# Row maxima in two pieces with six heads of the last unit ahead, attention scores between the output matmuls, and three-plus-three key stack copies issued by ScalarE

## The chip, the cores and the metric

The kernel runs on one core of one Trainium2 chip. The metric is device time in microseconds (us), from one launch; three runs of the kernel before gave 255.14, 258.35 and 257.46 us, median 257.46. Engines are named as the profile names them: PE is TensorE, DVE is VectorE, ACT is ScalarE, POOL is GpSimd, and SPq is the part of SyncE that issues DMAs. PSUM has eight banks of 512 float32 columns (`PB[:, bank, :]`).

## The reference, cut to what matters

There are two layers on `x` of shape (2, 512, 128). Layer 0 is a modulated linear map followed by an eight-head attention over 512 positions of depth 16; layer 1 is a modulated linear map, an attention among 16 heads *within each row* (called the mixture here, since it mixes the heads of one position), and a mixture of experts with eight experts of 512 hidden units:

```python
attn = softmax(einsum('bhqd,bhkd->bhqk', q, k) * scale)      # layer 0, 8 heads
x = x + pad(attn @ v, then o_w by blocks) + y                # y: modulated linear map of x
kx = modulated_linear(x, s, k...).reshape(B, N, 16, 8)       # layer 1: q = k = v = kx
A = softmax(einsum('bnhd,bnjd->bnhj', kx, kx) / sqrt(8))
x2 = modulated_linear(A @ kx, s, o...)
gate = softmax(x2 @ Wg + bg); keep the top two, normalised, as combine_w
out = x + sum_e combine_w[e] * (gelu(x2 @ W1[e] + b1[e]) @ W2[e] + b2[e])
```

The softmax of layer 0 subtracts the row maximum, so a row's maximum over 512 keys has to be known before its exponentials are taken.

## The kernel before, in words

The 1,024 rows are cut into four *units* of 256 rows (u = 0 to 3; units 0 and 1 are batch 0, 2 and 3 batch 1). Every unit passes three stages: attention (index v), mixture and gate (index c), experts (index u). Units 0 and 1 do their attention ahead of a loop over u; in the loop, pass u does the experts of unit u, the mixture of unit c = u + 1 and the attention of unit v = u + 2. So passes 0 and 1 have all three stages, pass 2 has experts and mixture, and pass 3 experts alone.

Each engine has its own instruction stream, written out by hand in the order in which it executes; semaphores join the streams. An engine that waits holds all that stands behind it in its stream. Nothing is scheduled by a planner.

One pass of the loop on PE has three parts, and the change and the prediction speak of each:

- **The maxima part.** `up` (L576 to L578) computes the hidden layer of experts 0 to 3, in eight halves of six matmuls; ACT takes GELU from two PSUM banks (`gelus`, L870). Between the halves stand `max_scores` (L462): for each of the eight heads of unit v, two matmuls of 512 columns into two alternating banks, from which DVE takes the row maximum (`row_max`, L1024). At the end DVE splits the maxima into three bf16 parts (`minus_max`, L1031 to L1034), PE transposes them (`max_rows`, L469), ACT copies them (L791) and SP copies them by DMA into three further rows of the query stack (L281). So the second set of scores comes out with the maximum already subtracted. `combine_rows` and `start_output` (L557 to L565) start the output of the pass.
- **The score part.** `down` (L596) is the output matmul of an expert, in two calls of eight matmuls each (one for each 128 rows). Between the calls stand `prob_scores` (L480): 16 half-heads of unit v, two matmuls each, into two alternating banks; ACT takes the exponential of each (`probs`, L802).
- **The tail.** `values` (L490, attention times values, in two groups of heads), `up` of experts 5 to 7, `down` of experts 4 to 7, and small matmuls for the attention's normalisation (`denominators` L501, `reciprocals` L510), its output projection (`attn_out` L520), the keys of the mixture (`keys` L531), and the mixture's way back (`mix_back` L538, `mix_out` L544, `gate_scores` L550).

DVE in the meantime works through the mixture of unit c, called the mixture chain here: `key_sums` (L1070, with one product on POOL, L220), `mix_scores`, `mix_sums`, `mix_values` (L1096), `mix_value_sums` (L1109), `mix_normalise` (L1115), with the weighted sums of experts 0 to 3 (`add_expert`, L1176) in between, and the gate (`gating`).

Ahead of the first maximum stands the stack of queries and keys: q and k are split into three bf16 parts each (`heads` on ACT, L783, the high part; `low_parts` on DVE, L983 to L985, the others), and 24 DMAs of 128 KB, all issued by SP (`stack`, L273), put the parts in six-fold rows. PE's first `max_scores` waits for the twelve of batch 0 (`qst_ld0`, `kst_ld0`) and for the low parts of both batches (`kparts_ok`).

## Time and profile before

| | before |
|---|---|
| runs | 255.14, 257.46 (median), 258.35 us |
| the profiled execution | 255.85 us, of which the span of the trace is 253.9 us |
| busy share of the span | PE 88%, PE weight load 72%, DVE 66%, ACT 55%, POOL 16% |
| chain that ended last | PE 53%, DVE 26%, ACT 11%, issue 4%, DMA 2%, SP's queue 2% |
| granted TensorE clock | 1.000 over the span |

The profile holds one execution. The busy share of an engine is an average over stages with different limits, and matmuls are pipelined, so that a busy PE is not PE at its peak: the same 16 instructions of `down` are counted busy for some 1.95 us and follow each other in 1.79 us. The chain of waits, followed back from the end, tells which engine's work set the time at each moment.

### The profile page before, as it was taken

How to read it: one execution, taken by the hardware profiler on the slowest of the kernel's cores; microseconds unless marked ns; L12 is line 12 of the kernel's file. 1: busy time of each engine (PE TensorE's matmuls, PEld its weight loads, DVE VectorE, ACT ScalarE, POOL GpSimd, SP SyncE). 2: the span in 40 equal slices, each digit the busy share in tenths (PEclk: the TensorE clock that was granted, in tenths of full speed). 3: DMA queues.
4: the chain of work that ended last, by engine and by line, in shares of the span. 5: the costliest groups of instructions: out<-in, count | busy, mean ns of one | idle time of the engine just before them, and what ended most of it. 6: DMA issues, size and time to landing. Idle time of an engine off the chain costs nothing.

```text
span 253.9 us, 4517 instructions
## 1 busy us (share of the span) xinstructions
PE 223.7 (88%) x1779; PEld 182.4 (72%) x1779; DVE 166.7 (66%) x342; ACT 138.5 (55%) x290; POOL 40.9 (16%) x33
## 2 busy tenths in 40 slices
PE   2998777899988888978999889789999997999994
PEld 2488654347866666955799569558997996979994
DVE  1576889865789789939723999397249897520122
ACT  2138601852671375596875555968758863685420
POOL 7510077500500004000015200000152000000000
PEclk9999999999999999999999999999999999999999
DMA  6931771350000000000000000000000000000000
GB/s 159 385 139 47 204 204 45 117 217 2 3 1 3 0 0 3 2 0 4 0 3 0 21 3 3 0 3 0 3 0 25 0 0 3 0 22 3 0 3 21
DMA packets 6946, 10.43 MB, mean 41 GB/s; under 512 B 838, under 2 KB 6158, under 8 KB 6670
## 3 DMA queue, kind: packets, MB, share of 16 engines
q1 hardware_dynamic: 6926, 10.15, 12.6%
q8 instruction: 14, 0.23, 0.4%
q14 instruction: 6, 0.05, 0.1%
HBM read 6.43 MB, written 0.52 MB: 27 GB/s over the span
## 4 chain that ended last, share of the span: by engine, by line
PE 53%; DVE 26%; ACT 11%; issue 4%; DMA 2%; SPq 2%; POOL 1%; DVEq 0%; ACTq 0%; POOLq 0%
PE PB L596 18%; DVE nmax L1024 11%; PE PB L576 5%; PE PB L490 4%; ACT hT L870 4%; PE PB L578 3%; DVE weighted L1109 3%; PE PB L577 3%; ACT pT L802 3%; PE PB L480 3%; DVE weighted L1096 3%; PE PB L462 2%; SPq L273 2%; POOL early L220 1%; PE PB L395 1%
## 5 line engine op out<-in xcount | busy, mean ns | idle before, releaser
L870 ACT ACTIVATE hT<-PB,early_in 128x256 f32<-128x256 f32 x128 | 51.0, 474 | 29.8 <-PE PB L578 29.6
L596 PE MATMUL PB<-w,hT 128*128 128x128 f32 x512 | 63.5, 277 | 0.2 <-DVE xT L1176 0.2
L596 PEld LDWEIGHTS PB<-w,hT 128*128 128x128 f32 x512 | 60.1, 192 | 1.2 <-issue 0.4
L1024 DVE TENSOR_REDUCE nmax<-PB 128x1 f32<-128x512 f32 x64 | 40.1, 684 | 9.9 <-PE PB L462 9.6
L576 PE MATMUL PB<-x2h,w1h 128*128 128x256 f32 x128 | 41.0, 320 | 1.9 <-ACT hT L870 1.1
L802 ACT ACTIVATE pT<-PB 128x512 f32<-128x512 f32 x64 | 35.1, 595 | 13.2 <-PE PB L480 12.9
L1176 DVE SCALAR_TENSOR_TENSOR xT<-PB,comb,xT 128x128 f32<-128x128 f32 x48 | 14.6, 346 | 33.9 <-PE PB L596 33.6
L577 PE MATMUL PB<-x2l,w1h 128*128 128x256 f32 x128 | 35.7, 279 | 0.0
L578 PE MATMUL PB<-x2h,w1l 128*128 128x256 f32 x128 | 35.7, 279 | 0.0
L576 PEld LDWEIGHTS PB<-x2h,w1h 128*128 128x128 f32 x128 | 24.2, 189 | 5.7 <-ACT hT L870 3.4
L417 PE MATMUL PB<-ones 128*128 128x128 f32 x170 | 25.4, 278 | 0.9 <-DVE parts L985 0.9
L577 PEld LDWEIGHTS PB<-x2l,w1h 128*128 128x128 f32 x128 | 24.1, 189 | 0.3
L417 PEld LDWEIGHTS PB<-ones 128*128 128x128 f32 x170 | 22.7, 192 | 2.1 <-DVE parts L985 1.3
L578 PEld LDWEIGHTS PB<-x2h,w1l 128*128 128x128 f32 x128 | 24.1, 188 | 0.0
L220 POOL TENSOR_TENSOR early<-early 128x1152 f32<-128x1152 f32 x4 | 11.4, 2859 | 45.5 <-DVE early L1059 45.3
L348 POOL TENSOR_TENSOR xT<-xT,parts 128x256 f32<-128x256 f32 x8 | 5.8, 730 | 79.3 <-ACT parts L860 79.3
L1096 DVE TENSOR_TENSOR weighted<-early 128x2048 f32<-128x2048 f32 x8 | 18.2, 2288 | 0.1
L1109 DVE TENSOR_TENSOR weighted<-weighted 128x2048 f32<-128x2048 f32 (+2 forms) x12 | 16.8, 1402 | 0.4
L490 PE MATMUL PB<-pT,vaug 128*32 128x256 f32 x256 | 15.5, 382 | 0.5 <-ACT early L822 0.5
L480 PE MATMUL PB<-qst,kst 99*128 99x256 bf16 x64 | 11.1, 274 | 5.0 <-ACT pT L802 4.9
L462 PE MATMUL PB<-hT 96*128 96x512 bf16 x32 | 11.7, 385 | 4.2 <-DVE nmax L1024 1.8
L462 PE MATMUL PB<-kst,qst 96*128 96x512 bf16 x32 | 11.0, 386 | 2.9 <-DVE nmax L1024 2.7
(146 smaller groups left out, 281.7 us busy)
## 6 DMA issues: line engine op xcount, KB each, us to landing
pT<-in_w SPq DMA_DIRECT2D x1, 2048.0 KB, 10.6
w<-in_w SPq DMA_DIRECT2D x1, 2048.0 KB
hT<-parts SPq DMA_DIRECT2D x12, 128.0 KB, 2.6
qst<-parts SPq DMA_DIRECT2D x6, 128.0 KB, 2.4
kst<-parts SPq DMA_DIRECT2D x6, 128.0 KB, 2.4
late_in<-in_late SPq DMA_DIRECT2D x1, 718.0 KB, 7.0
pT<-in_cut SPq DMA_DIRECT2D x3, 192.0 KB, 6.5
xT<-in_xT SPq DMA_DIRECT2D x2, 256.0 KB, 4.3
```

Source lines behind the costliest of these rows:

```text
L417: mm(PB[:, bank, 0:P], ones[:, :], ones[:, :], start=True, stop=True)
L462: mm(PB[:, MAXB + n % 2, :], QST[u // HALVES][0:STACK, h, queries(u, i)], KST[u // HALVES][0:STACK, h, :], start=True, stop=True).then_inc ...
L490: last = mm(PB[PAD * hh:PAD * (hh + 1), SMALL, 0:UT], vaug[:, b * NT + kt, g * GROUP + hh, :], pT[:, g, hh, kt, :], start=(kt == 0), stop= ...
L576: mm(here, w1h[:, e, cut], x2h[:, :], start=True, stop=False)
L577: mm(here, w1h[:, e, cut], x2l[:, :], start=False, stop=False)
L578: last = mm(here, w1l[:, e, cut], x2h[:, :], start=False, stop=True)
L596: last = mm(PB[:, OUTB[e], t * P:(t + 1) * P], hT[:, k % RING, f, t * P:(t + 1) * P], w2[:, e, f, :], start=(f == 0), stop=(f == FT - 1))
L802: go(pT[:, h // GROUP, h % GROUP, 2 * half:2 * half + 2, :], PB[:, PROBB + n % 2, :].rearrange("p (k t) -> p k t", k=2), ACT.Exp, scale=SC ...
L870: go(hT[:, k % RING, f, :], PB[:, HIDB + f // 2, (f % 2) * UT:(f % 2 + 1) * UT], ACT.Gelu_apprx_tanh, bias=early_in[:, EARLY["b1"]][:, e * ...
L1024: v_.tensor_reduce(nmax[:, u, i, h:h + 1], PB[:, MAXB + n % 2, :], AX.X, ALU.max, negate=True).then_inc(s["smax_red"], 1)
L1096: last = v_.tensor_tensor(weighted[:, t, :, :].rearrange("p r (h d) -> p r h d", d=DH1), weights, window(t, [[DH1, H1], [DH1, H1], [1, DH1 ...
L1109: link(v_.tensor_tensor(weighted[:, :, 0:n, :], weighted[:, :, 0:n, :], weighted[:, :, n:2 * n, :], ALU.add))
```

## The change

The change has three parts.

**Key stack copies.** The six DMAs of the keys of batch 0 are issued by ACT (`key_stack`); SP keeps the six of the queries, then waits for the key copies before it issues the stacks of batch 1. On ACT the copies stand around the copy of batch 1's query projection (`heads(1, 0, 5)`), and the copy of batch 1's key projection (`heads(1, 1, 7)`) now comes behind the second three copies and the first conversion of expert weights (`round_w1(0)`).

**Maxima.** The maxima of units 2 and 3 are split and transposed in two pieces of four heads each (`PIECES`). The first six heads of unit 3 have their maxima taken in the tail of pass 0 instead of in pass 1 (`next_max`), in banks that are free there (`max_psum`). In pass 1 two heads are left.

**Scores.** In passes 0 and 1 the 16 half-heads stand in pairs between the eight `down` calls of experts 0 to 3, with `up` of expert 4 in the middle; its GELU stands behind the exponentials on ACT. `values` comes in one piece, its second group into another bank (`value_bank`). The small steps of the tail are in another order on PE, ACT and DVE. On DVE, `mix_values` and the adds alternate otherwise, the row maxima of unit 3 stand between `denominators` and `gating`, and `first_residual(1)` stands a few steps earlier ahead of the loop. POOL's key product waits for the gate of the same pass (`comb_ok`). The stores of units 0 and 1 stand behind all pieces of the maxima on SP.

Passes 2 and 3 keep their order. Each stream has as many instructions of each kind as before, apart from two more pieces of maxima (four small DVE instructions, one transposition, one copy and two DMAs for each).

The first place is ACT's stream at the head of the kernel (`parts` are the high parts of the projections, `w1h` the converted expert weights). Before:

```order
L777 ACTIVATE early<-early,early_in 128x512 x2
L783 ACTIVATE parts<-PB,early_in 128x512 x2
L877 ACTIVATE w1h<-pT 128x1024
L783 ACTIVATE parts<-PB,early_in 128x512 x2
L877 ACTIVATE w1h<-pT 128x1024 x3
L852 ACT_TABLE_LOAD
```

and with the change:

```order
L832 ACTIVATE early<-early,early_in 128x512 x2
L838 ACTIVATE parts<-PB,early_in 128x512 x2
L939 DMA hT<-parts 16x8x512 x3
L838 ACTIVATE parts<-PB,early_in 128x512
L939 DMA hT<-parts 16x8x512 x3
L932 ACTIVATE w1h<-pT 128x1024
L838 ACTIVATE parts<-PB,early_in 128x512
L932 ACTIVATE w1h<-pT 128x1024 x3
L907 ACT_TABLE_LOAD
```

The last of the four high parts has moved behind six DMAs and a conversion.

The second place is PE's stream in the score part of pass 0 (`w,hT` is `down`, `qst,kst` the scores, `identb,nparts` the transposition of maxima). Before, from the last matmul of `up` for expert 4 on:

```order
L578 MATMUL PB<-x2h,w1l 128x256
L596 MATMUL PB<-w,hT 128x128 x8
L480 MATMUL PB<-qst,kst 128x256 x8
L596 MATMUL PB<-w,hT 128x128 x4
L480 MATMUL PB<-qst,kst 128x256 x6
```

and with the change, from the start of the part on:

```order
L584 MATMUL PB<-b,combT 128x128
L615 MATMUL PB<-w,hT 128x128 x4
L499 MATMUL PB<-qst,kst 128x256 x4
L488 MATMUL PB<-identb,nparts 24x128
L615 MATMUL PB<-w,hT 128x128 x4
L499 MATMUL PB<-qst,kst 128x256 x4
```

Two half-heads follow each `down` call where before three or four did (before, the first two calls had none).

The third place is DVE's stream at the end of the mixture chain of pass 0 (`rec` is `denominators`, `parts<-early,PB` is `normalise`, `y` is `first_residual`, the last row of each is `take_keys`). Before:

```order
L1115 TENSOR_TENSOR early<-mixr,srec 128x256
L1041 RECIPROCAL rec<-PB 128x16
L1125 TENSOR_TENSOR glog<-PB,late_in 128x16
L1128 TENSOR_REDUCE gmax<-glog 128x2
L1129 TENSOR_TENSOR gsub<-glog,gmax 128x16
L1046 TENSOR_TENSOR parts<-early,PB 128x512
L1053 SCALAR_TENSOR_TENSOR y<-PB,early_in,xy 128x128 x2
L1059 TENSOR_TENSOR early<-PB,late_in 128x512
```

and with the change:

```order
L1186 TENSOR_TENSOR early<-mixr,srec 128x256
L1112 RECIPROCAL rec<-PB 128x16
L1095 TENSOR_REDUCE nmax<-PB 128x1 x8
L1117 TENSOR_TENSOR parts<-early,PB 128x512
L1102 CAST nparts<-nmax 128x2x4
L1103 TENSOR_TENSOR nmres<-nmax,nparts 128x2x4
L1104 CAST nparts<-nmres 128x2x4
L1105 TENSOR_TENSOR nparts<-nmres,nparts 128x2x4
L1124 SCALAR_TENSOR_TENSOR y<-PB,early_in,xy 128x128 x2
L1095 TENSOR_REDUCE nmax<-PB 128x1 x2
L1130 TENSOR_TENSOR early<-PB,late_in 128x512
```

Ten of the twelve row maxima that moved out of pass 1 stand in these rows; the other two follow behind `gate_logits`.

The diff, cut to its core:

```diff
-        PIECES = [(0, slice(0, GROUP)), (0, slice(GROUP, H0))] + [(u, slice(0, H0)) for u in range(1, U)]
+        HALF_HEADS = (slice(0, GROUP), slice(GROUP, H0))
+        PIECES = [(0, heads) for heads in HALF_HEADS] + [(1, slice(0, H0))] + [(u, heads) for u in range(2, U) for heads in HALF_HEADS]
+        PIECE_BANK = (SMALL, SMALL, OUTB[1], OUTB[0], SMALL, PROBB + 1, SMALL)
+        def pieces_of(v):
+            return 2 * v - 1, 2 * v
...
+        def value_bank(u, g):
+            return MAXB if u >= 2 and g else SMALL
+        def max_psum(u, h, i):
+            n = (u * H0 + h) * TU + i
+            return PB[:, (MAXB if u < U - 1 or h >= GROUP + 2 else PROBB if h < GROUP else HIDB) + n % 2, :]
...  # SP
-            for b in range(B):
-                for high in (True, False):
-                    stack(b, 0, high)
-                    stack(b, 1, high)
+            stack(0, 0, True)
+            stack(0, 0, False)
+            sp.wait_ge(s["kst_ld0"], 16 * PARTS)
+            for high in (True, False):
+                stack(1, 0, high)
+                stack(1, 1, high)
...
-            for u in range(2, U):
-                minus_max(u + 1)
-                store(u - 2)
+            for n in range(3, 7):
+                minus_max(n)
+            store(0)
+            store(1)
...  # POOL, second_key_products
+                    pool.wait_ge(s["comb_ok"], c)
...  # PE, maxima part
-                if u and v is not None:
+                pe.wait_ge(s["x2_split"], u + 1)
+                if u == 1:
                     pe.wait_ge(s["glog_ok"], u + 1)
                     free_output(u * E - 3)
-                    max_scores(v, 0)
-                pe.wait_ge(s["x2_split"], u + 1)
+                    pe.wait_ge(s["smax_red"], ((U - 1) * H0 + GROUP + 2) * TU)
...
+                        if u == 0 and i == 4:
+                            max_rows(3)
+                        if u == 1 and i == 5:
+                            pe.wait_ge(s["K2_ok"], v)
+                            max_rows(6)
...
-                        elif u and v is not None and i < 2 * RING - 1:
-                            max_scores(v, i + 1)
+                        if u == 1 and i in (0, 2):
+                            max_scores(v, 6 + i // 2)
...  # PE, score part and tail of passes 0 and 1
+                    down(u, 0, 0)
+                    pe.wait_ge(s["K2_ok"], v)
+                    pe.wait_ge(s["init_ok"], u + 1)
+                    pe.wait_ge(s[f"nm_ld{one}"], 16 * TU)
+                    prob_scores(v, range(0, 2))
+                    if u == 0:
+                        max_rows(two)
+                    down(u, 0, 1)
+                    prob_scores(v, range(2, 4))
...  # and so on in pairs; up(u, RING) ahead of down(u, 2, 0)
+                    values(v, 0)
+                    values(v, 1)
+                    up(u, RING + 1)
+                    denominators(v)
+                    next_max(0)
+                    down(u, RING, 0)
+                    up(u, RING + 2)
+                    next_max(1)
+                    down(u, RING, 1)
+                    next_max(2)
+                    up(u, RING + 3)
+                    next_max(3)
+                    reciprocals(v)
+                    mix_back(c)
+                    down(u, RING + 1, 0)
+                    attn_out(v)
+                    down(u, RING + 1, 1)
+                    mix_out(c)
+                    if v + 1 < U:
+                        pe.wait_ge(s["gelu_ok"], (u + 1) * E * FT)
+                    next_max(4)
+                    keys(v)
+                    down(u, RING + 2, 0)
+                    gate_scores(c)
+                    next_max(5)
+                    down(u, RING + 2, 1)
...  # ACT
+            def key_stack(high):
+                act.wait_ge(s["khi_ok" if high else "kparts_ok"], 1)
+                for g, part in enumerate(K_PARTS):
+                    if (part == 0) == high:
+                        act.dma_start(KST[0][g:STACK:PARTS, :, :], parts[:, 0, 1, part, :]).then_inc(s["kst_ld0"], 16)
...
             heads(0, 1, 1)
+            key_stack(True)
+            heads(1, 0, 5)
+            key_stack(False)
             round_w1(0)
-            heads(1, 0, 5)
             heads(1, 1, 7)
...
-                gelus(u, RING)
-                if v is not None:
-                    probs(v, range(0, 6))
+                    probs(v, range(0, 2))
+                    if u == 0:
+                        max_rows(pieces_of(v)[1])
+                    probs(v, range(2, 8))
                     mix_exp(c)
-                    probs(v, range(6, 2 * H0))
+                    probs(v, range(8, 2 * H0))
+                    gelus(u, RING)
                     take_values(v, 0)
...  # DVE, passes 0 and 1
+                    if u:
+                        row_max(v, range(6, H0))
+                        minus_max(6)
+                    else:
+                        row_max(v, range(5, H0))
+                        minus_max(4)
                     key_sums(c)
...
+                    denominators(v)
+                    if v + 1 < U:
+                        row_max(v + 1, range(0, GROUP))
+                    normalise(v)
+                    if v + 1 < U:
+                        minus_max(5)
+                    first_residual(v)
```

## Rows read from the trace of the kernel before

**Rows 1.** Stages: busy us (count) of PE, PEld, DVE, ACT, POOL; clock; DMA.

```profile
88.30:102.50 14.20, 12.54 (x79) 9.55 (x79) 12.96 (x40) 8.47 (x20) 2.58 (x1) 1.00 0.00 1
102.50:118.90 16.40, 13.88 (x114) 11.32 (x117) 11.88 (x19) 12.16 (x23) 0.00 (x0) 1.00 0.01 2
118.90:138.60 19.70, 19.55 (x197) 17.05 (x197) 9.44 (x14) 13.76 (x32) 3.50 (x5) 1.00 0.00 1
138.60:153.00 14.40, 12.34 (x74) 8.83 (x72) 13.29 (x38) 7.58 (x19) 2.68 (x2) 1.00 0.04 10
153.00:169.40 16.40, 13.88 (x113) 11.30 (x113) 11.90 (x19) 12.12 (x23) 0.00 (x0) 1.00 0.01 2
169.40:189.20 19.80, 19.65 (x194) 16.88 (x193) 10.17 (x19) 13.77 (x31) 3.22 (x5) 1.00 0.00 1
```

**Rows 2.** Chain of waits, passes 0 and 1: start us, us, what.

```profile
150.44 0.49 PE PB L462 x2
...
157.84 1.28 ACT L802
...
162.87 0.89 PE PB L596 x8
163.76 0.23 PE PB L480 x2
...
169.45 1.86 PE PB L490 x32
...
172.88 1.86 PE PB L490 x32
```

**Rows 3.** Timeline of ACT, score part of pass 1: start us, us, instruction, [idle before <-releaser].

```profile
166.21 1.68 ACT L802 ACTIVATE pT<-PB 128x512 f32<-128x512 f32 x3 [0.52 <-PE PB L480]
```

**Rows 4.** Timeline of DVE, end of the maxima part of pass 1.

```profile
150.71 1.29 DVE L1024 TENSOR_REDUCE nmax<-PB 128x1 f32<-128x512 f32 x2 [0.23 <-PE PB L462]
152.04 0.17 DVE L1031 CAST nparts<-nmax 128x16 bf16<-128x16 f32 x1
...
152.88 1.36 DVE L220 TENSOR_TENSOR early<-early 128x1152 f32<-128x1152 f32 x1
```

**Rows 5.** Timeline of PE, pass 2: first hidden-layer matmul and first output matmul.

```profile
189.18 0.37 PE L576 MATMUL PB<-x2h,w1h 128*128 128x256 f32 x1
...
198.16 2.05 PE L596 MATMUL PB<-w,hT 128*128 128x128 f32 x16
```

**Rows 6.** Timeline of DVE, the mixture chain of pass 0.

```profile
102.33 1.36 DVE L220 TENSOR_TENSOR early<-early 128x1152 f32<-128x1152 f32 x1
...
113.32 0.61 DVE L1176 SCALAR_TENSOR_TENSOR xT<-PB,comb,xT 128x128 f32<-128x128 f32 x2 [3.80 <-PE PB L596]
...
125.32 0.42 DVE L1115 TENSOR_TENSOR early<-mixr,srec 128x256 f32<-128x256 f32 x1
```

**Rows 7.** Line L273, SP's stack copies: ns minimum, median, maximum; first and last start us.

```profile
L273 SPq DMA_DIRECT2D hT<-parts x12: 598/609/1066, 22.1 to 29.8; - x12
```

**Rows 8.** Chain of waits at the head of the kernel: the last stack copy's landing.

```profile
29.81 2.42 DMA hT<-parts
```

**Rows 9.** Timelines of ACT and DVE at the head of the kernel.

```profile
22.31 0.69 ACT L783 ACTIVATE parts<-PB,early_in 128x512 bf16<-128x512 f32 x1 [0.20 <-PE PB L431]
22.90 1.05 ACT L877 ACTIVATE w1h<-pT 128x1024 fp32r<-128x1024 f32 x1
23.85 1.26 ACT L783 ACTIVATE parts<-PB,early_in 128x512 bf16<-128x512 f32 x2
...
25.24 0.69 DVE L985 TENSOR_TENSOR parts<-weighted,parts 128x512 bf16<-128x512 f32 x1
...
27.69 0.75 DVE L983 SCALAR_TENSOR_TENSOR weighted<-PB,early_in,parts 128x512 f32<-128x512 f32 x1
...
29.55 1.28 DVE L1003 TENSOR_TENSOR vaug<-PB,late_in 128x512 f32<-128x512 f32 x2
32.78 4.92 DVE L1024 TENSOR_REDUCE nmax<-PB 128x1 f32<-128x512 f32 x8 [1.95 <-PE PB L462]
```

More of the change, by code:

```diff
@@ L1214, in _ @@
             row_max(2, range(2, 3))
+            first_residual(1)
             gate_probs(0)
@@ new lines, in _ @@
+                    first_residual(v)
+                    if v + 1 < U:
+                        row_max(v + 1, range(4, 5))
+                    take_keys(v)
+                    gate_logits(c)
+                    if v + 1 < U:
+                        row_max(v + 1, range(5, 6))
+                    gating(c)
+                else:
+                    if c is not None:
+                        key_sums(c)
+                        mix_scores(c)
+                        mix_sums(c)
+                        mix_values(c, 0)
```

190 lines of the change are left out of this document (84 added, 106 removed).

## The prediction

> **What bounds the kernel now.** I read the table of stages first, then the chain of waits through one pass, then the timelines of the engine that the chain names.
>
> The stages [rows 1] are the maxima part, the score part and the tail of pass 0, and the same three of pass 1. In both tails PE is busy for all but 0.15 us, so they go at PE's pace. In the other four stages PE is not the limit: it is busy for 12.54 of 14.20, 13.88 of 16.40, 12.34 of 14.40 and 13.88 of 16.40 us, and busy time flatters it. In the maxima parts DVE is busy for 12.96 of 14.20 and 13.29 of 14.40 us: the row maxima go by pairs of 1.29 us [rows 4] with the gate's small steps between them, and PE waits for banks. In the score parts the pace is a round of PE and ACT: three exponentials take 1.68 us and ACT then idles 0.52 us [rows 3], because PE runs one `down` call (0.89 us [rows 2]) before it gives the next scores; PE in turn waits for the third score's bank. Neither engine is full. How far a maxima part could fall is seen in pass 2, which has no maxima: from its first hidden-layer matmul to its first output matmul 198.16 − 189.18 = 8.98 us [rows 5], against 14.4 us in pass 1.
>
> **Head of the kernel.** Before, SP issues twelve copies at about 0.61 us, with a gap some 0.65 [rows 7]; the last is issued at 29.81 and lands 2.42 us later [rows 8], and the first row maximum starts at 32.78 [rows 9]. No row shows what a DMA issue costs on ACT. From below I take nothing, from above 1.07 us, SP's longest; I use 0.65, since SP's rows are the nearest.
>
> ACT ends the key projection's high part at 23.0, issues three copies until 24.95, copies batch 1's query part (0.6) until 25.55, and waits for the low parts of the keys, which DVE ends at 25.93 [rows 9]. Three more issues end at 27.9; the last lands at 27.25 + 2.42 = 29.7. That is 2.5 us earlier than before. But behind them in ACT's stream stand a conversion (0.95 net) and batch 1's key part (0.65), until 29.5; before, that key part was done at 25.1. DVE's low parts of it, which started at 27.69, start at 29.5, and with their 1.86 us (27.69 to 29.55) and the value tiles (1.28 us) DVE is free for the first row maximum at 32.65. Gain: 0.1, booked as 0. With free issues the same sum gives 25.95 + 1.6 + 3.14 = 30.7, a gain of 2.1 us; with 1.07 us it is a loss of 2.0 us. The Trainium skill (DMA: Bandwidth & Descriptors, section "Issuing engines are not separate DMA queues") says that starting DMAs from several engines saves only the initiating time, which is usually small beside the transfer. Here the row speaks against "small": twelve issues are over 7 us beside a landing of 2.42. By the rule the copies' term of the sum is 0; by the row alone it would be −2.5.
>
> **Pass 0, maxima part: +0.8.** The same twelve row maxima and gate steps stand on DVE, which paces it. The split into two pieces adds four small instructions, 152.88 − 152.04 = 0.84 us [rows 4]. `first_residual` only changes its place. First output matmul at 103.3.
>
> **Score parts: −3.4 and −3.5.** A round is now one `down` call and two half-heads: 0.89 + 2 × 0.23 = 1.35 us on PE [rows 2] against 2 × 0.56 = 1.12 us on ACT [rows 3], so PE paces it. The second score of a round needs the bank of the second of the round before: its exponential ends about 1.55 us after that round began, where PE comes to it after 1.58; so next to no wait. Eight rounds give 10.8 us, `up` of expert 4 1.57 (from 169.45 + 1.86 to 172.88 [rows 2]), a transposition 0.2, and 0.4 for the first rounds, in which ACT is still loading its table (1.28 us [rows 2]): 13.0 us in place of 16.4, and 12.9 in pass 1, which has no transposition. The GELU of expert 4, now behind the exponentials, costs ACT 1.28 + 1.57 us beside the two `values` of 1.86 us each: covered. SP's copies for the second piece are wanted four rounds after the first, some 5 us beside less than 3 for two issues and a landing: covered.
>
> **Pass 0, tail: +3.3.** The 19.7 us of before [rows 1] stay, as the same matmuls stand in another order. Six heads of maxima are added at 0.49 us [rows 2], 2.9 us, and a transposition. What decides is DVE. Its mixture chain took 125.74 − 102.33 = 23.4 us, of which 3.80 was a wait for PE [rows 6]; that wait goes, since the adds now stand where their experts are ready. So the chain takes 19.9 us and ends at 103.1 + 19.9 = 123.0. PE reaches the second of the six heads after 103.3 + 13.0 + 3.8 (`values`) + 3 × 1.6 (two `up`, `denominators` with the first head, counted as one) + 0.9 = 125.8; DVE has then done both maxima of the first head (123.3 + 1.29 = 124.6). Later heads go by pairs of 1.29 us beside 1.4 to 2 us of PE work. One short wait is left: the eighth row maximum and `normalise` (0.7) before `attn_out`, about 0.3 us. Queued behind DVE's row maxima are `normalise`, `first_residual` and `take_keys`; PE waits for each, and each comes with less than 0.3 us to spare. The gate stands last on DVE. Its steps are what pass 1's maxima part holds beside 16 maxima and the split, 14.4 − 10.3 − 0.8 = 3.3 us [rows 1, 4]; about half of it falls into pass 1, where it is wanted only at the sixth half, 5 us on. POOL's product, which waits for it, is wanted later still.
>
> **Pass 1, maxima part: −5.2.** Two heads are left. PE needs the 8.98 us of pass 2 [rows 5] and the two heads, part of which fit where PE waits for GELU: 9.2 us in place of 14.4. DVE has half the gate (1.7), four maxima (2.6) and the split (0.8) to do, 5.1 us from the start of the pass; PE's transposition is due behind five halves and two heads, at about 5.8.
>
> **Pass 1, tail: 0.** 19.8 us, at PE's pace; DVE's chain ends some 5 us before `mix_back`.
>
> Passes 2 and 3 are unchanged: in pass 2 the mixture's exponential stands on ACT behind the GELU of the first four experts, so an earlier key tile does not help.
>
> **Sum:** 0 + 0.8 − 3.4 + 3.3 − 5.2 − 3.5 + 0 = −8.0 us. Against the profiled execution, 255.85 − 8.0 = 247.85, say **247.8 us**. The median of the runs shown lies 1.6 above that execution and the lowest 0.7 below it.
>
> **Rivals.**
>
> *Head gains* (chance 0.18): ACT issues cheaply, the first maximum comes up to 2.1 us earlier: 245.8. For it: ACT's rows show no issue. Against: SP's rows do.
>
> *VectorE late in pass 0* (0.11): the mixture chain takes its old 23.4 us, because the adds or the exponential on ACT hold it as before. It ends at 126.5, the first head's maxima at 128.1, and PE waits 2.3 us and a little more behind: 250.5. For it: the 3.80 us wait was for an add. Against: that add moved behind `mix_values`.
>
> *The scores are not interleaved in effect* (0.11): ACT keeps its 0.52 us of idle time in every round, which then lasts 2 × 0.56 + 0.52 = 1.64, not 1.35; 16 rounds cost 4.6 us: 252.4. For it: that is the round trip seen now [rows 3]. Against: it arose as the third score of a group waited for the first one's bank, and no group has a third now.
>
> *Both* (0.06): 255, no change that shows.
>
> *Slower, by ScalarE's queue* (0.04): an issue on ACT holds the stream far longer than on SP. With x us for each, the first row maximum starts at 28.35 + 6x (both groups of three in series with the two copies, the conversion and DVE's 3.14 us), so it is 6x − 4.4 us later than now. Above x = 2.1 this eats the 8.0 us, above 3.2 the kernel is slower by over 2%. SP's longest of twelve is 1.07 us, so little speaks for it.
>
> **Chances and range.** The forecast has 0.50. About 2% (5.1 us) is what a measurement of this kernel can tell from no change, so faster means below 252.3. Faster: forecast, cheap issues, VectorE late, and a third of the score rival: 0.83. Within 2%: the rest of the score rival and both together: 0.13. Slower: 0.04. The range goes from 244.0 (cheap issues, and 1.8 us of pass 1's maxima part and the tails better than booked) to 252.3 (the score rival, or VectorE late with the median 1.6 above the profiled run).
>
> **What would show it.** In the trace after: the first row maximum near 32.7, with the stack's landing near 29.7; pass 0 about 0.7 us longer than its 50.3 us, but with twelve more row maxima; pass 1 about 42 in place of 50.6 us; rounds of the score parts near 1.4 us with PE idle under 0.1 us in each; the mixture chain of pass 0 ending about 20 us after its start; passes 2 and 3 as long as before. The forecast is wrong if PE waits for row maxima for over 1 us in the tail of pass 0, if ACT idles 0.5 us a round, or if the batch 1 key part on ACT comes later than 30.

## The result and the profile after

The changed kernel runs in 248.77 us, the median of four executions (247.98 to 249.66), against 256.8 us (255.14 to 258.35) for the kernel before beside it. The ratio is 0.969, with a 95% interval of 0.962 to 0.976. It is faster. The forecast was 247.8 us.

The profiled execution took 248.65 us, 246.8 of it span; that of before took 255.85 with a span of 253.9. The spans differ by 7.1 us, and that is what the stages below add up to. The stages of after, to be held against [rows 1] (stretch in us from the span's start, its length, then busy us and count of PE, PEld, DVE, ACT and POOL, the granted clock, and the DMA share and GB/s):

```profile
89.40:105.86 16.46, 14.08 (x79) 10.56 (x80) 14.22 (x44) 8.59 (x21) 2.57 (x1) 0.90 0.01 1
105.86:118.54 12.68, 12.68 (x111) 11.27 (x110) 11.70 (x17) 10.05 (x19) 0.00 (x0) 1.00 0.01 2
118.54:140.56 22.02, 21.75 (x208) 18.34 (x208) 18.63 (x41) 15.60 (x36) 2.18 (x3) 1.00 0.00 1
140.56:150.51 9.95, 9.36 (x66) 7.71 (x65) 9.44 (x21) 7.55 (x20) 4.01 (x3) 1.00 0.01 4
150.51:163.24 12.73, 12.63 (x110) 11.27 (x110) 8.59 (x15) 9.91 (x18) 0.00 (x0) 1.00 0.04 12
163.24:182.13 18.89, 18.89 (x193) 16.86 (x193) 10.43 (x22) 14.39 (x32) 2.18 (x3) 1.00 0.00 1
```

| Stage | before, us | after, us | difference | predicted |
|---|---|---|---|---|
| head, up to pass 0 | 88.3 | 89.4 | +1.1 | 0 |
| pass 0, maxima part | 14.2 | 16.5 | +2.3 | +0.8 |
| pass 0, score part | 16.4 | 12.7 | −3.7 | −3.4 |
| pass 0, tail | 19.7 | 22.0 | +2.3 | +3.3 |
| pass 1, maxima part | 14.4 | 9.9 | −4.5 | −5.2 |
| pass 1, score part | 16.4 | 12.7 | −3.7 | −3.5 |
| pass 1, tail | 19.8 | 18.9 | −0.9 | 0 |
| passes 2 and 3, to the end | 64.7 | 64.7 | 0 | 0 |
| sum | | | −7.1 | −8.0 |

Two stages lost more than was booked, the head and the maxima part of pass 0, and pass 1's maxima part gained 0.7 us less. In the first row above the granted clock is 0.90, and it was 1.00 in every stage of [rows 1]. This was not expected. Shorter stretches of the same profile, in the same columns, show both places:

```profile
31.60:35.50 3.90, 3.87 (x16) 3.06 (x17) 2.50 (x5) 2.33 (x3) 0.92 (x1) 0.57 0.62 162
100.00:104.00 4.00, 3.92 (x18) 2.78 (x16) 2.94 (x6) 1.92 (x5) 2.25 (x1) 0.57 0.00 0
```

At 0.50 the clock is at 1.2 instead of 2.4 GHz, and these 4 us are mostly at that level. Ahead of each stands a wait of PE (timeline of PE: start us, us, line, operation, what, [idle before and what ended it]):

```profile
31.63 1.66 PE L436 MATMUL PB<-ones 128*128 128x128 f32 x8 [2.33 <-DVE parts L1056]
...
98.46 0.39 PE L481 MATMUL PB<-kst,qst 96*128 96x512 bf16 x1 [1.95 <-DVE nmax L1095]
...
101.47 0.41 PE L596 MATMUL PB<-x2l,w1h 128*128 128x256 f32 x1
```

The last row is a matmul that takes 0.28 us elsewhere. In the kernel before, PE's wait at the first place was 0.47 us and its longest at the second 0.81 us, and the clock stayed at 1.00 at both.

Where the first wait comes from is seen on ACT (ACTq is its queue of DMA issues) and then on DVE, to be held against [rows 9]:

```profile
23.12 1.96 ACTq L939 DMA_DIRECT2D hT<-parts  x3
25.12 0.69 ACT L838 ACTIVATE parts<-PB,early_in 128x512 bf16<-128x512 f32 x1 [2.04 <-issue]
26.05 1.87 ACTq L939 DMA_DIRECT2D hT<-parts  x3
27.97 1.06 ACT L932 ACTIVATE w1h<-pT 128x1024 fp32r<-128x1024 f32 x1 [2.16 <-issue]
28.93 0.67 ACT L838 ACTIVATE parts<-PB,early_in 128x512 bf16<-128x512 f32 x1
```

```profile
29.64 0.75 DVE L1054 SCALAR_TENSOR_TENSOR weighted<-PB,early_in,parts 128x512 f32<-128x512 f32 x1 [1.77 <-ACT parts L838]
...
31.49 1.28 DVE L1074 TENSOR_TENSOR vaug<-PB,late_in 128x512 f32<-128x512 f32 x2
33.76 1.29 DVE L1095 TENSOR_REDUCE nmax<-PB 128x1 f32<-128x512 f32 x2 [0.98 <-PE PB L481]
```

Three issues hold ACT's stream for 1.87 to 1.96 us, 0.62 to 0.65 us each. The key part of batch 1 is done at 29.6 instead of 25.1, 4.5 us late, DVE's low parts of it start at 29.64 instead of 27.69, and PE, which waits for them, stands idle for 2.33 us. Then it runs four fill matmuls, at 1.2 GHz for a part of them, before it reaches the first scores. (A fill is a matmul of ones whose result nobody reads; `fill`, L436, is in the kernel before too. The profile counts two matmuls for each fill, so these four are the x8 of the row at 31.63.) The first row maximum starts at 33.76; it started at 32.78.

The second wait has its cause in the order on DVE. The first piece's split (four small steps, 95.24 to 96.02) now stands in the middle of the maxima part, and eight small steps of the gate stand right behind it (96.05 to 97.68). For 2.5 us DVE gives no row maximum, and PE has no other work in its order there. The gate's steps stood at this place before too, behind `first_residual(1)`, and DVE gave no row maximum for 2.1 us (93.58 to 95.67). But PE then had two shorter waits, the first for `first_residual`'s `y`, with a half of `up` between them:

```profile
94.15 0.71 PE L531 MATMUL PB<-wk,y 128*128 128x128 f32 x4 [0.81 <-DVE y L1053]
...
96.42 0.39 PE L462 MATMUL PB<-kst,qst 96*128 96x512 bf16 x1 [0.44 <-DVE nmax L1024]
```

In the changed kernel `y` is ready earlier, so PE does not stop for it and comes to the row maxima sooner: 0.81 + 0.44 and the split's 0.8 make 2.05 us, and one wait of 1.95 is what is left. So the wait is longer by the split, and it is in one piece because `first_residual(1)` moved. This is read from the rows; no run put `first_residual(1)` back.

### The profile page after: what moved, and what is told of

The parts are those of the page before. It is cut to its first block, busy times and chain, and to the rows that moved or that the text cites. A ratio compares the mean times of both kernels' runs of the same rounds, so it can differ in the third digit from the quotient of the medians.

```text
span 246.8 us, 4538 instructions
## 1 busy us (share of the span) xinstructions
PE 222.6 (90%) x1781; PEld 184.5 (75%) x1781; DVE 168.6 (68%) x350; ACT 137.6 (56%) x292; POOL 42.0 (17%) x33
## 4 chain that ended last, share of the span: by engine, by line
PE 55%; DVE 29%; ACT 8%; issue 4%; POOL 1%; DMA 1%; ACTq 1%; DVEq 0%; POOLq 0%
PE PB L615 16%; DVE nmax L1095 10%; PE PB L595 5%; PE PB L509 4%; PE PB L596 4%; PE PB L597 4%; PE PB L499 3%; DVE weighted L1180 3%; PE PB L481 3%; DVE weighted L1167 3%; PE PB L436 2%; ACT hT L925 2%; POOL early L220 1%; PE PB L414 1%; PE PB L584 1%
## 5 line engine op out<-in xcount | busy, mean ns | idle before, releaser
L925 ACT ACTIVATE hT<-PB,early_in 128x256 f32<-128x256 f32 x128 | 50.7, 474 | 27.9 <-PE PB L597 27.7
L615 PE MATMUL PB<-w,hT 128*128 128x128 f32 x512 | 64.9, 277 | 0.2 <-DVE xT L1247 0.2
L595 PEld LDWEIGHTS PB<-x2h,w1h 128*128 128x128 f32 x128 | 24.5, 192 | 5.8 <-ACT hT L925 4.1
L436 PE MATMUL PB<-ones 128*128 128x128 f32 x170 | 26.3, 285 | 2.8 <-DVE parts L1056 2.8
L436 PEld LDWEIGHTS PB<-ones 128*128 128x128 f32 x170 | 23.7, 199 | 4.2 <-DVE parts L1056 3.1
L596 PEld LDWEIGHTS PB<-x2l,w1h 128*128 128x128 f32 x128 | 24.6, 192 | 0.3
L220 POOL TENSOR_TENSOR early<-early 128x1152 f32<-128x1152 f32 x4 | 12.5, 3134 | 48.8 <-DVE early L1130 46.3
L481 PE MATMUL PB<-hT 96*128 96x512 bf16 x32 | 12.3, 414 | 2.4 <-DVE nmax L1095 2.0
L354 POOL TENSOR_TENSOR w1l<-pT,w1h 128x1024 fp32r<-128x1024 f32 x4 | 9.3, 2342 | 22.2 <-DVE nmax L1095 22.2
```

What stands on the lines that cost most here:

```text
L436: mm(PB[:, bank, 0:P], ones[:, :], ones[:, :], start=True, stop=True)
L481: mm(max_psum(u, h, i), QST[u // HALVES][0:STACK, h, queries(u, i)], KST[u // HALVES][0:STACK, h, :], start=True, stop=True).then_inc(s["s ...
L595: mm(here, w1h[:, e, cut], x2h[:, :], start=True, stop=False)
L596: mm(here, w1h[:, e, cut], x2l[:, :], start=False, stop=False)
L615: last = mm(PB[:, OUTB[e], t * P:(t + 1) * P], hT[:, k % RING, f, t * P:(t + 1) * P], w2[:, e, f, :], start=(f == 0), stop=(f == FT - 1))
L925: go(hT[:, k % RING, f, :], PB[:, HIDB + f // 2, (f % 2) * UT:(f % 2 + 1) * UT], ACT.Gelu_apprx_tanh, bias=early_in[:, EARLY["b1"]][:, e * ...
```

## The experiments

The kernel before ran 52 more times beside these experiments, and these runs say how much the clock is worth here. Eight with a mean granted clock of 1.00 took 255.3 to 256.0 us, 255.6 on average; 32 with 0.990 to 0.994 averaged 256.9; nine with 0.984 to 0.988 averaged 258.0; three with 0.978 averaged 259.0. So much of the spread from one execution to the next goes with the clock, at some 1.2 us for each 0.7% of it. All times below are medians, and all ratios are to the kernel before in the same runs.

### The order of scores

The score parts are put back into the old order: both pieces are waited for first, four scores, then half-heads with three scores between them, and the fifth expert's GELU ahead of the exponentials. The two pieces and the six heads ahead stay.

```diff
-                    prob_scores(v, range(0, 2))
...
-                    down(u, 0, 1)
-                    prob_scores(v, range(2, 4))
...
+                    up(u, RING)
+                    down(u, 1, 0)
+                    down(u, 1, 1)
...
+                    pe.wait_ge(s[f"nm_ld{two}"], 16 * TU)
+                    prob_scores(v, range(0, 4))
+                    for p, first in enumerate((4, 7, 10, 13)):
+                        down(u, 2 + p // TU, p % TU)
+                        prob_scores(v, range(first, first + 3))
```

> As the changed kernel, but both pieces are waited for before the first score, the scores of passes 0 and 1 stand in front of and between the output half-heads as in the kernel before, and ScalarE takes the hidden units of the fifth expert ahead of the exponentials. The theory that a round of score pairs and half-heads, 1.33 us, is set by the sum of what TensorE and ScalarE do when they stand grouped, and by TensorE alone when they alternate: the score parts grow from 12.7 us to about 16.4 in both passes, 256 us in all. The rival that the two pieces, not the order of scores, gave the gain: score parts grow by under 1.5 us each, at most 251.5.

Measured: 255.93 us (253.94 to 257.79), ratio 0.996 (0.993 to 1.000). Nearly all of the gain is gone. The score parts of this kernel, in the columns of the stages above, and a round on ACT:

```profile
104.94:121.28 16.34, 13.82 (x111) 11.26 (x110) 12.68 (x17) 12.09 (x23) 0.00 (x0) 1.00 0.01 2
...
153.29:169.27 15.98, 13.46 (x109) 11.10 (x109) 9.25 (x15) 11.82 (x22) 0.00 (x0) 1.00 0.03 9
```

```profile
113.72 1.08 ACT L849 ACTIVATE pT<-PB 128x512 f32<-128x512 f32 x2 [0.52 <-PE PB L499]
```

They are 3.7 and 3.3 us longer than those of the changed kernel, and ACT's 0.52 us of idle time of [rows 3] is back. In the changed kernel a pair of exponentials starts every 1.33 to 1.36 us and ACT waits 0.25 us for it, while PE is busy for 12.68 of 12.68 us:

```profile
115.72 1.09 ACT L857 ACTIVATE pT<-PB 128x512 f32<-128x512 f32 x2 [0.25 <-PE PB L499]
117.08 1.08 ACT L857 ACTIVATE pT<-PB 128x512 f32<-128x512 f32 x2 [0.27 <-PE PB L499]
```

So PE now sets the pace of a round. In the old order PE waits for no landing of a piece in either score part; it waits ten times for an exponential, 4.8 us in all. So it is the order that costs here, although both pieces are waited for, and the rival, that the pieces and not the order gave the gain, falls.

### Waiting for each piece by itself

The scores alternate as in the change, but the first one waits for both pieces.

```diff
+                    if u == 0:
+                        max_rows(two)
+                    pe.wait_ge(s[f"nm_ld{two}"], 16 * TU)
                     prob_scores(v, range(0, 2))
-                    if u == 0:
-                        max_rows(two)
...  # ACT: max_rows ahead of the first exponentials
```

> As the changed kernel with its interleaved scores, but the first score waits for the second piece of the maxima as well as for the first. The theory that two pieces hide the split, the transposition and the landing (2.4 us) of the second piece behind the first scores: pass 0's score part grows by about 2.5 us, pass 1's by 0 to 1 (its second piece holds two heads), 251.5 us. The rival that the second piece has landed by then in any case: 248.8.

Measured: 252.24 us (252.13 to 254.64), ratio 0.987 (0.980 to 0.994), wholly above the changed kernel's interval of 0.962 to 0.976. Pass 1's score part is 12.72 us, as in the change; pass 0's is 17.02. Its wait, and the clock behind it:

```profile
106.15 0.23 PE L488 MATMUL PB<-identb,nparts 128*24 128x128 bf16 x1
109.27 1.03 PE L499 MATMUL PB<-qst,kst 99*128 99x256 bf16 x4 [2.89 <-DMA qst<-nmT]
```

```profile
109.00:112.00 3.00, 2.73 (x13) 2.44 (x14) 0.00 (x0) 1.08 (x2) 0.00 (x0) 0.50 0.00 0
```

The wait for the second piece's landing was expected at 2.5 us and is 2.89. The remaining 1.4 or so of the 4.3 us come with some 3.4 us at 1.2 GHz behind it, which was not expected. Waiting for each piece by itself is worth 3.5 us here, in pass 0 alone.

### The six heads ahead

All eight heads of the last unit are taken in pass 1 again, in two pieces.

```diff
-                        if u == 1 and i in (0, 2):
-                            max_scores(v, 6 + i // 2)
+                        if u == 1 and i < 2 * RING - 1:
+                            max_scores(v, i + 1)
...
                     def next_max(h):
 
-                        if v + 1 < U:
-                            max_scores(v + 1, h)
+                        pass
...  # and so on DVE and ACT
```

> As the changed kernel (248.8 us median), but no head of the last unit is taken ahead in pass 0: its eight pairs of maxima stand in pass 1 again, in two pieces. The theory that the six heads ahead are work that TensorE pays for where it stands, at 0.49 us a pair, and that in pass 1's maxima part they stood on VectorE's row maxima: pass 0's tail shrinks from 22.0 us to about 19.2 (six pairs less), pass 1's maxima part grows from 9.95 us to about 14.4 (what it was before), so about +1.7 us, 250.5. The rival that the heads were hidden behind other work where they stood before, so that moving them was worth nothing: both parts change by the same 2.9 us, 248.8.

Measured: 252.23 us (249.07 to 253.0), ratio 0.978 (0.968 to 0.988). The interval overlaps that of the changed kernel (0.962 to 0.976), so the stages have to tell. Pass 0's tail, pass 1's maxima part, and a stretch within the latter:

```profile
118.40:137.28 18.88, 18.88 (x198) 17.08 (x197) 10.73 (x24) 14.71 (x33) 2.18 (x3) 1.00 0.00 1
137.28:154.11 16.83, 13.55 (x75) 10.22 (x74) 13.96 (x35) 8.26 (x23) 3.97 (x3) 0.90 0.01 2
141.00:144.00 3.00, 3.00 (x12) 2.45 (x13) 1.85 (x4) 0.84 (x2) 1.96 (x2) 0.50 0.00 0
```

The tail is 3.1 us shorter than the 22.0 of the changed kernel: six heads at 0.49 us [rows 2] are 2.9. The maxima part grows by 6.9 us instead of the 4.5 expected. It has the same split in its middle as pass 0, PE waits 1.99 us there (until 140.32), and the clock falls behind that too. So of the 3.5 us by which the medians differ, 1.4 are what was expected (4.5 less 3.1). Some 0.8 more are a term that the expectation left out, the second split on DVE, and the remaining 1.3 or so go with the clock: one execution of the four, at a clock of 0.993 instead of 0.973 to 0.979, took 249.07 us. No run takes these two apart.

### The head

Four kernels bear on the head: three are the changed kernel with an edit there, one is the kernel before with the new head. In the first the key copies go back to SP's queue.

```diff
...  # SP
+            for b in range(B):
+                for high in (True, False):
+                    stack(b, 0, high)
+                    stack(b, 1, high)
...  # ACT
-            key_stack(True)
+            round_w1(0)
             heads(1, 0, 5)
-            key_stack(False)
-            round_w1(0)
             heads(1, 1, 7)
```

> The changed kernel with its head undone: all stack copies are issued by SP again and ScalarE's stream at the head is as before; the loop stays changed. Theory (the head costs time: batch 1's key part stands behind three DMA issues and a conversion on ScalarE, PE idles 2.33 us for it and then runs at half clock): first row maximum at 32.8 us in place of 33.76, granted clock 1.00 there, total 1.0 us less, about 247.7. Rival (the copies on ScalarE's queue gain what they were moved for, and the loop's stages lost the missing us): total 1 to 2 us more, about 250.

Measured: 247.71 us (246.49 to 248.2), ratio 0.964 (0.958 to 0.970). The intervals of the two ratios overlap (0.962 to 0.976 for the changed kernel), so the times don't settle it; the traces show that the head is short again. PE's wait for the split is back at 0.47 us, the clock is 1.00 there, and the first row maximum starts at 32.80 and pass 0 at 88.29 us, where the kernel before has 32.78 and 88.28. In pass 0 the clock falls as it did:

```profile
31.00:36.00 5.00, 3.17 (x19) 2.13 (x19) 3.21 (x7) 0.00 (x0) 2.38 (x2) 1.00 0.77 201
98.00:102.00 4.00, 4.00 (x18) 3.24 (x19) 2.97 (x5) 1.08 (x3) 2.56 (x1) 0.57 0.00 0
```

The second keeps the copies on ACT, but puts batch 1's key part ahead of the second group of three, and the conversion of a weight behind it.

```diff
             key_stack(True)
             heads(1, 0, 5)
+            heads(1, 1, 7)
             key_stack(False)
             round_w1(0)
-            heads(1, 1, 7)
```

> The changed kernel with batch 1's key part ahead of the second three copies and of the conversion on ScalarE; the copies stay on ScalarE's queue. Theory (the copies land early enough, and only the key part behind them was late): key part done at 26.4 us in place of 29.6, VectorE free at 30.9, the last copy issued at 27.7 and landed at 30.6 to 31.3, first row maximum at 31.3 in place of 33.76, total 2.4 us less, about 246.3. Rival (copies from two queues land later, and the landing sets the start): first row maximum at 32.5 or later, total at most 1.2 us less.

Measured: 246.76 us (246.58 to 248.33), ratio 0.963 (0.957 to 0.969), which again overlaps that of the changed kernel. ACT, then DVE and PE:

```profile
25.02 1.27 ACT L838 ACTIVATE parts<-PB,early_in 128x512 bf16<-128x512 f32 x2 [2.03 <-issue]
25.95 1.87 ACTq L939 DMA_DIRECT2D hT<-parts  x3
```

```profile
29.54 1.28 DVE L1074 TENSOR_TENSOR vaug<-PB,late_in 128x512 f32<-128x512 f32 x2
32.12 2.48 DVE L1095 TENSOR_REDUCE nmax<-PB 128x1 f32<-128x512 f32 x4 [1.30 <-PE PB L481]
```

```profile
31.71 0.59 PE L481 MATMUL PB<-hT 96*128 96x512 bf16 x2 [0.87 <-DMA hT<-parts]
```

The key part is now done at 26.3, DVE is free at 30.8 as expected, but the first row maximum starts at 32.12 and not at 31.3: PE waits for the last landing. With copies issued from both queues a landing takes 3.6 us (the median of the profile's six on either queue) instead of 2.6 (the median of its twelve in the kernel before, of which [rows 8] shows the last, 2.42). Pass 0 starts at 87.61 us, 0.7 earlier than in the kernel before; three later kernels with this head have 87.3 to 88.0.

The third kernel is the kernel before with nothing but the head of the change: the key copies on ACT's queue and what stands behind them.

```diff
...  # SP as in the change
+            key_stack(True)
+            heads(1, 0, 5)
+            key_stack(False)
             round_w1(0)
-            heads(1, 0, 5)
             heads(1, 1, 7)
```

> The kernel before with the first key copies issued from ScalarE's queue as in the changed kernel, and nothing else. TensorE's wait for the split of the keys is 2.33 us instead of 0.47, the first row max stands at 33.2 (32.8 in the kernel before) and pass 0 starts at 88.7 to 88.8 (88.28) where the clock stays at 1.00, at 33.8 and 89.1 to 89.4 where it falls behind that wait: 0.4 to 1.1 us more, 257.0 to 257.7. The rival that the head's copies gain once the other parts of the change are away: 88.2 or less, 256.6.

Measured: 257.59 us (256.35 to 259.12), ratio 1.001 (0.996 to 1.005), so its time can't be told from that of the kernel before. Its profiled execution shows the mechanism at its worst: PE waits the same 2.33 us, the clock is then at 0.50 for more than 6 us, and pass 0 starts at 90.36, 2.1 us late.

```profile
31.00:37.50 6.50, 5.75 (x22) 4.47 (x23) 4.47 (x7) 3.04 (x4) 2.39 (x2) 0.50 0.60 160
```

The fourth is the changed kernel with ten more fill matmuls in the wait.

```diff
-            for ready, count in (("qparts_ok", 5), ("kparts_ok", 4)):
+            for ready, count in (("qparts_ok", 15), ("kparts_ok", 4)):
```

> As the changed kernel (248.8 us median), with ten more fill matmuls behind the split of the queries in the head, where TensorE waits 2.33 us for the split of the keys. Ten fills take 1.2 to 1.4 us (ten took 1.38 just ahead of them), so the wait falls to about 1. The theory that a TensorE without work is what the granted clock falls behind: it stays at 1.00 from 30 to 40 us, the first row max stands at 33.2 or 33.3, as in the two kernels with this head whose clock did not fall, and pass 0 starts at 88.7 rather than 89.1 to 89.4, about 0.6 less, 248.2 us. The rival that the clock falls there by other causes: 89.4, 248.8.

Measured: 247.62 us (247.45 to 248.61), ratio 0.963 (0.959 to 0.967). The added fills take twice what was expected, since the ten of 1.38 us that it went by are five in the code; so they fill the whole wait, and PE goes without a gap from the first fill to the scores:

```profile
27.88 4.87 PE L436 MATMUL PB<-ones 128*128 128x128 f32 x38 [0.43 <-DVE parts L1056]
```

From 31 to 36 us the clock is at 1.00, the first row maximum starts at 33.00 and pass 0 at 88.49. This is one profile, and without fills the clock held here in two profiles of six, so for the head alone it does not show that the fills did it. In the same profile the clock was then low for nearly 7 us in pass 0, twice as long as in the others, and that stage took 17.3 us:

```profile
31.00:36.00 5.00, 4.44 (x30) 3.19 (x29) 4.73 (x8) 2.88 (x4) 2.18 (x1) 1.00 0.61 162
97.00:104.00 7.00, 6.45 (x24) 4.84 (x25) 5.08 (x9) 1.92 (x5) 2.57 (x1) 0.51 0.00 1
```

### Fills against the falls of the clock

Eight fill matmuls stand behind the first piece's transposition in pass 0, where PE waits 1.95 us.

```diff
                             max_rows(3)
+                            fill(PROBB + 1, 8)
```

> The changed kernel with eight matmuls on ones, whose result nobody reads, in the gap of 1.95 us in which PE waits for row maxima in the maxima part of pass 0 (96.5 to 98.46 us). Clock theory (PE ran at half clock from 100.3 to 103.6 because it had stood idle): granted clock 1.00 over the part, its length 15.0 us in place of 16.46, total 1.5 us less, about 247.2. Rival (VectorE's row maxima set the part's length, and the low clock cost nothing): length 16.4 as before, total the same.

Measured: 246.99 us (246.61 to 249.44), ratio 0.965 (0.958 to 0.972), which overlaps that of the changed kernel; the stages tell. The fills take 2.05 us (96.13 to 98.18), just the time of the wait. The clock stays at 1.00 and the maxima part takes 15.14 us instead of 16.46 (16.25 to 17.34 in the six other kernels of this order without fills there), while the head, which this kernel did not touch, falls as in the changed one:

```profile
32.00:37.00 5.00, 5.00 (x25) 3.74 (x24) 3.93 (x7) 1.91 (x3) 3.15 (x2) 0.66 0.73 192
96.00:104.00 8.00, 7.58 (x51) 5.95 (x51) 7.39 (x20) 3.75 (x10) 2.58 (x1) 1.00 0.00 1
```

The kernel "best" joins this with the key part first.

```diff
             key_stack(True)
             heads(1, 0, 5)
+            heads(1, 1, 7)
             key_stack(False)
...
                             max_rows(3)
+                            fill(PROBB + 1, 8)
```

> Both edits: batch 1's key part ahead of the second three copies, and eight idle matmuls in the gap of pass 0. Theory: the two savings add, 2.4 + 1.5 = 3.9 us less than the changed kernel, about 244.9 us, with a granted clock of 0.99 to 1.00. Rival (the row maxima or the landing set both places): less than 1.5 us, about 247.5.

Measured: 247.49 us (245.54 to 248.22), ratio 0.962 (0.958 to 0.967). The two savings did not add in the median. In its profile both stages are short (pass 0 starts at 87.98, its maxima part takes 15.14), and the clock falls at a third place, in pass 2, which no edit touched:

```profile
203.40 0.44 PE L557 MATMUL PB<-late_in,early 128*128 128x128 f32 x2 [1.44 <-DVE early L1187]
```

```profile
204.00:208.00 4.00, 3.99 (x19) 3.88 (x20) 1.14 (x4) 0.26 (x1) 0.00 (x0) 0.57 0.00 0
```

Every kernel so far waits there for 1.44 to 1.49 us, the kernel before too. The next one moves the mixture's transposition behind a half-head:

```diff
-                    if c is not None:
-                        mix_back(c)
                     for e in range(RING, E):
                         down(u, e, 0)
+                        if c is not None and e == RING:
+                            mix_back(c)
                         down(u, e, 1)
```

> As the kernel best (key part first, eight fill matmuls before pass 0's sixth hidden half: 247.5 us median, 245.5 where the granted clock was 0.999), and in pass 2 the transposition of the mixture stands behind one output half-head (0.95 us) instead of ahead of it. TensorE waits 1.44 us for it there in every kernel so far, and in the profile of best the granted clock fell to 0.50 for 3 us right behind that wait. If the wait is work that a half-head can fill: 0.95 us less and no fall of the clock there, 245.5 us median. The rival that the wait moves to the output of the mixture or to the gate and on to pass 3, or that the clock falls elsewhere: 247.5.

Measured: 247.43 us (245.54 to 247.79), ratio 0.966 (0.961 to 0.970); nothing gained. The half-head that took its place has to wait for an accumulation that stands behind the mixture chain on DVE, and for longer:

```profile
203.29 1.13 PE L615 MATMUL PB<-w,hT 128*128 128x128 f32 x8 [2.05 <-DVE xT L1248]
```

So DVE's chain sets the end of that wait, and this other order of PE does not shorten it; further orders were not tried. In this profile the clock held behind the wait and the run took 245.54 us; the four others, with clocks of 0.992 to 0.993, have no trace. What can be changed as well is what PE does in the wait. The last of these kernels is "best" with ten fills there:

```diff
                     if c is not None:
+                        fill(PROBB + 1, 10)
                         mix_back(c)
```

> As the kernel best (key part first, eight fill matmuls in pass 0; 247.5 us median), with ten fill matmuls in pass 2 where TensorE waits 1.44 us for the mixture. Moving the transposition there gave nothing, since the half-head that took its place waited 2.05 us for VectorE. Fills shorten no wait, they only keep TensorE at work: if the medians of best and best2 hold a fall of the clock behind that wait, this one loses it and stands at 245.5 us, with clocks of 0.997 to 1.000. The rival that the clock falls elsewhere in most executions: 247.5 us with clocks of 0.992.

Measured: 245.9 us (245.48 to 246.17, six executions), ratio 0.956 (0.953 to 0.959). Its interval lies wholly below that of the changed kernel (0.962 to 0.976): it is faster than the kernel before and than the changed kernel. All six executions have clocks of 0.999 to 1.000. The row of the fills (ten, so twenty in the profile, of which this view's window leaves out the first), then pass 0's maxima part and the stretch where the clock fell in the changed kernel:

```profile
201.74 2.28 PE L436 MATMUL PB<-ones 128*128 128x128 f32 x19
203.86 0.38 PE L557 MATMUL PB<-late_in,early 128*128 128x128 f32 x2
```

```profile
87.90:103.03 15.13, 14.56 (x95) 11.38 (x96) 13.74 (x44) 8.60 (x21) 2.58 (x1) 1.00 0.01 1
...
95.00:103.00 8.00, 7.58 (x51) 5.90 (x50) 7.41 (x20) 3.74 (x10) 2.58 (x1) 1.00 0.00 1
```

The fills shorten no wait. The transposition starts 24.5 us after pass 2 does, against 23.9 without them, so they are a little too many. Pass 2 takes 32.7 us with them; without them 32.5 where the clock held, and 34.2 in the profile of "best", where it fell. That the medians of the two kernels ahead of it ("best" and the one with the moved transposition) hold falls at this very place is inferred from this run, since of those executions only one each has a trace.

The same ten fills were put into the kernel before.

> The kernel before with one edit, the ten fill matmuls in pass 2 where TensorE waits 1.44 us for the mixture. The kernel before is at 255.3 to 256.0 us with granted clocks of 1.00 in some executions and at 256.0 to 258.3 with 0.993 to 0.985 in the others. If the falls of its clock stand behind that wait as those of the kernel best did, nearly all executions have 0.998 to 1.000 and 255.6 us. The rival that they stand elsewhere, or that the fills delay what follows: 256.8 us as before.

Measured: 256.67 us (255.9 to 258.09, ten executions), ratio 0.999 (0.995 to 1.002). The rival holds: six of the ten executions still have a clock of 0.993 and two have 0.987 and 0.980, so the falls in the kernel before stand at other places too. The profiled execution of this kernel and that of the kernel before both had 1.00, so no trace shows where; this stays open.

## Why the prediction was right or wrong

**The score parts: right.** Forecast at −3.4 and −3.5 us, they came to −3.7 each, with rounds of 1.33 to 1.36 us where 1.35 was worked out. Putting the order back cost 3.7 and 3.3 us. The rival in which scores are not interleaved in effect is refuted.

**The head: the step failed.** It followed DVE to its free time, 32.65, and took that for the first row maximum. Issues at 0.62 to 0.65 us, DVE's start on the key part at 29.64 and its end at 32.77 are as worked out. What was left out is PE: its fills are queued behind the split of those keys, so they could not start until it was done. In two kernels with this head whose clock did not fall, the row maximum stands at 33.2 to 33.3 and pass 0 at 88.7 to 88.8, 0.4 to 0.5 us late; where it falls, pass 0 starts at 89.1 to 89.4, and in the kernel before with this head at 90.4. The rival of cheap issues is refuted, as an issue costs on ACT what it costs on SP [rows 7]; the rival of a slower kernel needed over 2.1 us for an issue (and by its own sum 2.9, not 3.2, for a loss of 2%). The landing was mis-sized too, at 2.42 us for 3.6; that does not bound the changed kernel, where PE comes later still, but it bounds the kernel with the key part first. By the rule of the Trainium skill (DMA: Bandwidth & Descriptors, section "Issuing engines are not separate DMA queues"), DMAs of several engines interleave on the same 16 engines. The trace agrees: the last of the twelve copies was issued by 27.9 us instead of 30.4, and the median landing grew from 2.6 to 3.6 us.

**Pass 0, maxima part: the mechanism was right and the size wrong.** Predicted at 15.0 us, it takes 15.13 to 15.14 where fills keep the clock up and 16.25 to 17.34 where it falls. The sum on DVE was right. The step that failed is the clock, which had no term: it was not asked what PE does while DVE splits, and that wait, free in itself because DVE sets the pace, cost 1.1 to 1.3 us (2.2 in one profile) through the clock. By the rows above, the move of `first_residual`, booked as free, had a part in it, as it joined two waits of PE into one.

**Pass 0, tail: +2.3 for +3.3.** The six heads are worth 3.1 us (22.0 against 18.88 without them), as worked out. The base was mis-sized: the old tail's 19.7 us is 18.9 in the new order, in pass 1 too. The matmuls are the same, and PE is busy for 18.89 us in place of 19.65. From start to start the `down` calls of pass 1's tail take 7.25 us in place of 7.65 and `up` 4.53 in place of 4.74, though `down` now stands in six stretches and not in five. Which of the changes of neighbour saves it was not tried. The mixture chain of [rows 6] took 19.7 us (105.37 to 125.05), where 19.9 was forecast (its own terms, 23.4 less 3.80, give 19.6), and PE waits 0.21 us for DVE ahead of the attention output. The rival in which VectorE is late is refuted.

**Pass 1, maxima part: −4.5 for −5.2.** The part was taken as pass 2's 8.98 us [rows 5] and a little; pass 2 itself now takes 9.27, and the two heads add 0.7.

**The whole.** 248.77 us lies 1.0 above the forecast and inside its range. The misses of the head (1.1) and of the maxima parts (1.5 and 0.7) are 3.3 us in all, and 2.4 of them are set off by tails that are 0.9 to 1.0 us better each and score parts that are 0.2 to 0.3 better. None of these was foreseen, so that the sum came so near is in part luck. Undone one by one, the parts of the change cost 7.2 us in the median (order of scores), 3.5 (waiting for each piece) and 3.5 (heads ahead), and undoing the key copies on ACT's queue gains 1.1; in the last two cases the intervals overlap that of the changed kernel. These don't add up to 8.0: the first undoes the second as well, and each moves the falls of the clock.

## What to carry to other kernels

A wait of TensorE behind another engine can cost more than its length, and even one that costs nothing in itself can: look at the granted clock behind it, and where the wait can't be removed, fill it with matmuls that nobody reads and that end where the wait ends. When DMA issues move to a compute engine, follow what stands behind them on that engine to the last consumer, its fills included. Alternate producer and consumer at the size of the pair of banks they share: here that gave nearly the whole gain.

## What the runs showed of the hardware

The clock fell to 0.50 behind waits of TensorE that are no longer than 2.9 us, and not each time. Behind the wait of 1.94 to 1.99 us in a maxima part it fell in all eight cases that are profiled without fills there, and in none of four with fills. Behind the 2.25 to 2.33 us in the head it fell in four profiles and held in two; behind the 1.36 to 1.55 us for a landing in the head, in three profiles with all copies on SP's queue, it held; behind the 1.44 to 1.49 us in pass 2 it fell in one of eleven; behind the 2.89 us for the second piece it fell, and behind the 2.05 us of the moved transposition it held. A fall lasted from 3 to nearly 7 us. It cost 0.3 to 0.7 us in the head and 1.6 there in the kernel before, 1.1 to 2.2 in pass 0's maxima part and 1.7 in pass 2. Why it falls behind one wait and not behind another of the same length stays open.

An issue on ScalarE's queue held ScalarE's stream for 0.62 to 0.65 us, about as long as SP's 0.61, and the median landing grew from 2.6 to 3.6 us when both queues issued.
